# An output projection of f16 halves in three products, its matrix split in the first pair's attention steps

**Profiler page.** How to read it: one execution, slowest core, us unless ns; L and a number is a source line. 1 busy time by engine, 2 the same in 40 slices (tenths; PEclk the granted TensorE clock), 3 DMA queues, 4 the chain that set the end, 5 groups by cost and what they waited for, 6 DMA issues and landing times. The chain is left out here.

```text
span 595.9 us, 16438 instructions; the slowest of 8 cores (591.0 to 595.9 us)
## 1 busy us (share of the span) xinstructions
PE 553.0 (93%) x6614; PEld 426.2 (72%) x6614; DVE 481.1 (81%) x714; ACT 396.7 (67%) x813; POOL 191.6 (32%) x238
## 2 busy tenths in 40 slices
PE   0479999999999999999999999999999999897897
PEld 0345689568857986797589768966896679665796
DVE  7998878787887887798779787988797869777775
ACT  0686676668666856785578567756775677566663
POOL 6103720471056006600750174027204710133132
PEclk9979999999999999999999999999999999999999
DMA  7923631362155115511640264025203664170000
GB/s 187 261 37 87 140 95 29 88 142 66 29 120 118 58 35 123 118 49 42 141 117 25 56 145 120 21 69 135 49 2 82 146 180 153 22 243 2 3 2 10
DMA packets 48491, 52.87 MB, mean 89 GB/s; under 512 B 7584, under 2 KB 35616, under 8 KB 47904
## 3 DMA queue, kind: packets, MB, share of 16 engines
q1 hardware_dynamic: 48416, 51.83, 35.6%
HBM read 23.36 MB, written 0.13 MB: 39 GB/s over the span
## 5 line engine op out<-in xcount | busy, mean ns | idle before, releaser
L675 DVE TENSOR_TENSOR PL<-PR 128x1024 f16<-128x1024 f32 x136 | 166.4, 1228 | 38.6 <-ACT PR L505 37.6
L662 DVE TENSOR_REDUCE maxes<-psS 128x2 f32<-128x1024 f32 x128 | 150.8, 1220 | 32.5 <-PE psS L827 32.5
L505 ACT ACTIVATE PR<-psS 128x1024 f32<-128x1024 f32 x136 | 139.7, 1027 | 42.9 <-PE psS L839 42.8
L388 POOL TENSOR_TENSOR K_lo<-Kf,K_hi 128x512 f16<-128x512 f32 x56 | 64.8, 1157 | 249.9 <-ACT Kf L471 227.6
L395 POOL TENSOR_TENSOR VP<-Vf,VP 128x256 f16<-128x256 f32 x136 | 92.6, 681 | 44.4 <-ACT VP L498 30.6
L742 PE MATMUL psV<-Wqkv_hi,W_mid 128*128 128x128 f16 x1088 | 96.7, 220 | 0.7
L742 PEld LDWEIGHTS psV<-Wqkv_hi,W_mid 128*128 128x128 f16 x1088 | 74.5, 98 | 17.1 <-issue 2.7
L850 PE MATMUL psK<-VP,PR 128*128 128x129 f16 x1088 | 84.9, 221 | 1.3 <-ACT PR L505 1.3
L839 PE MATMUL psS<-QA,KS 128*128 128x256 f16 x544 | 82.3, 274 | 0.9
L839 PE MATMUL psS<-QB,KU 65*128 65x256 f16 x544 | 80.8, 273 | 0.0
L850 PEld LDWEIGHTS psK<-VP,PR 128*128 128x128 bf16 x1088 | 71.6, 98 | 7.8 <-ACT PR L505 3.3
(11 more groups left out here) (273 smaller groups left out, 746.7 us busy)
## 6 DMA issues: line engine op xcount, KB each, us to landing
KS<-K_hi SPq DMA_DIRECT2D x64, 128.0 KB, 2.3
KS<-K_lo SPq DMA_DIRECT2D x64, 128.0 KB, 2.4
KU<-K_hi SPq DMA_DIRECT2D x64, 128.0 KB, 2.4
W_early<-in_experts SPq DMA_DIRECT2D x6, 768.0 KB, 5.9
W_mid<-in_experts SPq DMA_DIRECT2D x6, 768.0 KB, 11.2
W_early<-in_ctx SPq DMA_DIRECT2D x4, 1024.0 KB, 11.5
W_late<-in_experts SPq DMA_DIRECT2D x5, 768.0 KB, 12.2
Wqkv_raw<-in_L_xattn_Wkv SPq DMA_DIRECT2D x16, 128.0 KB, 3.4
```

What stands on the lines that cost most here:

```text
L388: nc.gpsimd.tensor_tensor(K_lo[:, slot, cols], Kf[:, u % 2, 0:unit_width(u)], K_hi[:, slot, cols], ALU.subtract).then_inc(k_lo2, 1)
L505: nc.scalar.activation(PR[:, buf, :], psS[:, buf, :], ACT.Exp, scale=S_SCALE).then_inc(probs, 1)
L662: nc.vector.tensor_reduce(maxes[:, u, 2 * i:2 * i + 2], guesses[:, 2 * i:2 * i + 2, :], AX.X, ALU.max).then_inc(guess_read, 1)
L675: nc.vector.tensor_tensor(PL[:, buf, :], PR[:, buf, :], hi, ALU.subtract).then_inc(rest, 1)
```

**Timings so far.**

- time, median of 3 runs: 601.93 us (601.59 to 680.48)
- profiled execution: its time, span of the slowest core: 597.58 us, 595.9 us
- spans of the 8 cores: 591.0 to 595.9 us
- granted TensorE clock, mean of a core: 0.984 to 0.992
- PE (TensorE matmul) busy: 553.0 us (93%)
- PEld (TensorE weight load) busy: 426.2 us (72%)
- DVE (VectorE) busy: 481.1 us (81%)
- ACT (ScalarE) busy: 396.7 us (67%)
- POOL (GpSimd) busy: 191.6 us (32%)

**Computes.**

```python
def _L0_xattn_ref(x, latents, ln_m_g, ln_m_b, ln_l_g, ln_l_b, Wq, Wkv, Wout):
    heads, dim_head = (16, 64)
    scale = dim_head ** (-0.5)
    x = layer_norm(x, ln_m_g, ln_m_b)
    lat = layer_norm(latents, ln_l_g, ln_l_b)
    q = lat @ Wq
    kv = jnp.concatenate([x, lat], axis=1) @ Wkv
    k, v = jnp.split(kv, 2, axis=-1)
    q, k, v = (split_heads(q), split_heads(k), split_heads(v))
    dots = jnp.einsum('bhid,bhjd->bhij', q, k) * scale
    attn = jax.nn.softmax(dots, axis=-1)
    out = jnp.einsum('bhij,bhjd->bhid', attn, v)
    out = out.transpose(0, 2, 1, 3).reshape(b, m, heads * dim_head)
    return out @ Wout

x = x + _L0_xattn_ref(ctx_1024, _layernorm(x), ...)
x = x + _L0_attn_ref(_layernorm(x), ...)
x = x + _L0_ffn_ref(_layernorm(x), ...)
```

**Change tried.** The matrix of the output projection and the turned outputs are each split into two f16 halves, high and low. Three products (high with high, high with low, low with high) replace one f32 product. ScalarE and VectorE split `Wout` in eight parts, in the first pair's attention steps 2, 3, 5, 6, 8, 9, 11, 12 (VectorE one step later); the halves of part m lie where the raw part m-1 lay, for which the tile has a ninth slot. Each output is split as it is copied: the high half on ScalarE as before, the low half in a new VectorE instruction, in the next pair's step 2. Two expert pieces leave the end of cross-attention; those of self-attention move on by two, and two more are split in the mixture. The last addition also scales.

```diff
@@ -78,7 +78,10 @@
 LAST_STEPS = (4, 5, 6, 7, 8, 9, 11, 12, 13, 14, 15, 16)
-OUTPUT_PIECES = ((8, 0), (8, 1), (8, 2), (8, 3), (9, 0), (9, 1), (9, 2))
+OUTPUT_PIECES = ((8, 0), (8, 1), (8, 2), (8, 3), (9, 0))
+
+WOUT_STEPS = (2, 3, 5, 6, 8, 9, 11, 12)
+O_UP = 16.0
@@ -103,8 +106,11 @@
         CX = experts.early[:, :, :, :, :].rearrange("p x w c n -> p (x w c) n")[:, 0:NT, :]
         O = sb("O", [P, 2, IH, 2 * XDH], F32)
-        OT = sb("OT", [P, INNER // P, NLAT], F32)
-        Wout = sb("Wout", [P, INNER // P, D], F32)
+        OT_hi = sb("OT_hi", [P, INNER // P, NLAT], F16)
+        OT_lo = sb("OT_lo", [P, INNER // P, NLAT], F16)
+
+        Wout = sb("Wout", [P, INNER // P + 1, D], F32)
+        Wo = Wout[:, :, :].bitcast(F16).rearrange("p m (x n) -> p m x n", x=2)
@@ -213,6 +219,9 @@
         o_copied = sem("o_copied")
         o_proj = sem("o_proj")
+        o_low = sem("o_low")
+        wout_hi = sem("wout_hi")
+        wout_lo = sem("wout_lo")
         x_in = sem("x_in")
@@ -312,7 +321,7 @@
             context(2)
             context(3)
-            sp.dma_start(Wout[:, :, :], ins["L0_xattn_Wout"].rearrange("(c p) n -> p c n", p=P)).then_inc(wout_in, 16)
+            sp.dma_start(Wout[:, 1:, :], ins["L0_xattn_Wout"].rearrange("(c p) n -> p c n", p=P)).then_inc(wout_in, 16)
             weights.load(sp, ins)
@@ -480,7 +489,7 @@
             def output_step(m):
                 act.wait_ge(o_turned, m + 1)
-                nc.scalar.copy(OT[:, m, :], psO).then_inc(o_copied, 1)
+                nc.scalar.activation(OT_hi[:, m, :], psO, ACT.Copy, scale=O_UP).then_inc(o_copied, 1)
@@ -530,6 +539,13 @@
                         if p + 1 < PAIRS and s in WEIGHT_STEPS:
                             weight_step(WEIGHT_STEPS.index(s))
+                        if p == 0 and s in WOUT_STEPS:
+                            m = WOUT_STEPS.index(s)
+                            if m == 0:
+                                act.wait_ge(wout_in, 16)
+                            else:
+                                act.wait_ge(wout_lo, m)
+                            nc.scalar.activation(Wo[:, m, 0, :], Wout[:, m + 1, :], ACT.Copy, scale=W_UP).then_inc(wout_hi, 1)
                         if 1 <= p <= experts.EARLY and s in EXPERT_STEPS:
@@ -650,6 +666,11 @@
                 key_step(p, 0)
+            def output_low(m):
+                dve.wait_ge(o_copied, m + 1)
+                nc.vector.scalar_tensor_tensor(OT_lo[:, m, :], psO, O_UP, OT_hi[:, m, :], ALU.mult,
+                                               ALU.subtract).then_inc(o_low, 1)
+
             def main():
@@ -697,6 +718,13 @@
                         if p + 1 < PAIRS and s - 1 in WEIGHT_STEPS:
                             weight_step(WEIGHT_STEPS.index(s - 1))
+                        if p > 0 and s == OUTPUT_STEP + 1:
+                            output_low(p - 1)
+                        if p == 0 and s - 1 in WOUT_STEPS:
+                            m = WOUT_STEPS.index(s - 1)
+                            dve.wait_ge(wout_hi, m + 1)
+                            nc.vector.scalar_tensor_tensor(Wo[:, m, 1, :], Wout[:, m + 1, :], W_UP, Wo[:, m, 0, :], ALU.mult,
+                                                           ALU.subtract).then_inc(wout_lo, 1)
                         if 1 <= p <= experts.EARLY and s - 1 in EXPERT_STEPS:
@@ -722,9 +750,11 @@
                 for x, i in OUTPUT_PIECES:
                     experts.low(nc, dve, x, i)
+                output_low(PAIRS - 1)
                 for i in range(IH):
                     dve.wait_ge(o_proj, i + 1)
-                    nc.vector.tensor_tensor(xs[:, i, :], psS[:, i, 0:D], xs[:, i, :], ALU.add).then_inc(x_done, 1)
+                    nc.vector.scalar_tensor_tensor(xs[:, i, :], psS[:, i, 0:D], 1.0 / (O_UP * W_UP), xs[:, i, :], ALU.mult,
+                                                   ALU.add).then_inc(x_done, 1)
@@ -790,7 +820,7 @@
                             wait_split(pe, u + 1, DC - 1)
                         if u == 1 and p > 1:
-                            pe.wait_ge(o_copied, p - 1)
+                            pe.wait_ge(o_low, p - 1)
                         if u == 2:
@@ -929,22 +959,27 @@
             def output():
-                def output_part(ms):
+                OTs = (OT_hi, OT_lo)
+
+                def output_part(ms, terms=TERMS):
                     for i in range(IH):
                         for m in ms:
-                            last = nc.tensor.matmul(psS[:, i, 0:D], OT[:, m, i * P:(i + 1) * P], Wout[:, m, :],
-                                                    start=(m == 0), stop=(m == OC - 1))
-                            if m == OC - 1:
-                                last.then_inc(o_proj, 1)
+                            for o, w in terms:
+                                last = nc.tensor.matmul(psS[:, i, 0:D], OTs[o][:, m, i * P:(i + 1) * P], Wo[:, m, w, :],
+                                                        start=(m == o == w == 0), stop=(m == OC - 1 and o == 1))
+                        if m == OC - 1 and o == 1:
+                            last.then_inc(o_proj, 1)
                 pe.wait_ge(probs, PAIRS * NS)
-                pe.wait_ge(wout_in, 16)
-                pe.wait_ge(o_copied, OC - 1)
+                pe.wait_ge(wout_lo, OC)
+                pe.wait_ge(o_low, OC - 1)
                 output_part(range(OC - 2))
...
                 output_part(range(OC - 2, OC - 1))
                 pe.wait_ge(o_copied, OC)
-                output_part(range(OC - 1, OC))
+                output_part(range(OC - 1, OC), TERMS[:2])
+                pe.wait_ge(o_low, OC)
+                output_part(range(OC - 1, OC), TERMS[2:])
@@ -1127,12 +1162,12 @@
             nc.scalar.activation(a_spare[:, 0:1], ident[:, 0:1], ACT.Exp)
-            experts.high(nc, act, 9, 3)
+            experts.high(nc, act, 9, 1)
             for c in range(DC):
...
                 nc.scalar.copy(YT[:, c, :], psH[:, c, 0:NLAT]).then_inc(turned_copied, 1)
             for i in range(2):
-                experts.high(nc, act, 10, i)
+                experts.high(nc, act, 9, 2 + i)
             act.wait_ge(weights.loaded, weights.LOADS)
@@ -1165,13 +1200,13 @@
                     copy_step(g - TURN_LAG)
                 if STEPS <= g < STEPS + 2:
-                    experts.high(nc, act, 10, 2 + g - STEPS)
+                    experts.high(nc, act, 10, g - STEPS)
...
             nc.scalar.copy(MT[:, :, :], psH[:, 0, 0:DC * OWN].rearrange("p (c n) -> p c n", c=DC)).then_inc(o_copied, 1)
             for i in range(2):
-                experts.high(nc, act, 11, i)
+                experts.high(nc, act, 10, 2 + i)
@@ -1190,9 +1225,8 @@
             nc.vector.tensor_scalar(side_mask[:, :], side_mask[:, :], A_SCALE, None, ALU.mult).then_inc(side_ready, 1)
             dve.wait_ge(side_ready, 2)
-            experts.low(nc, dve, 9, 3)
-            for i in range(2):
-                experts.low(nc, dve, 10, i)
+            for i in range(3):
+                experts.low(nc, dve, 9, 1 + i)
             dve.wait_ge(weights.loaded, weights.LOADS)
@@ -1231,7 +1265,7 @@
                     copy_step(g - TURN_LAG)
                 if g > STEPS:
-                    experts.low(nc, dve, 10, 1 + g - STEPS)
+                    experts.low(nc, dve, 10, g - STEPS - 1)
@@ -1246,7 +1280,7 @@
                                     ALU.add).then_inc(o_ready, 1)
             for i in range(2):
-                experts.low(nc, dve, 11, i)
+                experts.low(nc, dve, 10, 2 + i)
             dve.wait_ge(xb_ready, 1)
@@ -1432,7 +1466,7 @@
-LATE_PIECES = (0, 0, 2, 2, 1, 2, 2, 1, 2, 2, 2, 2, 2, 2)
+LATE_PIECES = (0, 0, 2, 2, 2, 2, 2, 2, 2, 2, 2, 2, 2, 2)
@@ -1499,7 +1533,7 @@
         Y_DOWN = 1.0 / (HID_UP * W_UP)
-        LATE = [(11, 2), (11, 3)] + [(x, i) for x in range(12, EX) for i in range(experts.pieces(x))]
+        LATE = [(x, i) for x in range(11, EX) for i in range(experts.pieces(x))]
         TURN_OF = [sum(LATE_PIECES[:x]) for x in range(len(LATE_PIECES) + 1)]
```

**Forecast.** The prediction took TensorE to set the pace in the attention steps, with little spare in the engines feeding it. It summed 601.9 + 5.0 - 1.3 + 0.2 to about 605.8 us and predicted 605.6 us, range 601.8 to 608.0.

**After the run.** The edit cost 0.68% of the run time.

The changed kernel takes 605.9 us (median of 8 runs, 604.13 to 607.8) against 601.76 us before: a ratio of 1.0068, 95% interval 1.005 to 1.0086, or 4.1 us more. One execution of the kernel before in each comparison, and one of a kernel further down (the splits alone), was slow, at 665 to 680 us, and the ratios and the medians of the cores' spans leave these out. The spans of the profiled execution are 596.5 to 603.1 us over the cores (591.0 to 595.9 us before). The profile before is of an execution of 597.58 us, faster than the timed ones that it stands for (600.85 to 603.07 us), so a lower clock in the profile after need not be due to the change.

A forecast was written before the change was run, and what follows sets the result against it.

The forecast's parts named there:

- TensorE sets the pace in the attention steps: Attention steps: TensorE works without a gap, 1.58 us a step; ScalarE's exponential is needed about 0.25 us after its end.
- Four stalls of 1.25 us, 5.0 us: First pair, steps 3, 6, 9 and 12: ScalarE waits for VectorE's subtraction, delaying exponential and TensorE 1.25 us each, +5.0 us.
- the strongest way to a shorter time: First pair: later steps take the stall back, leaving only the 1.3 us saved at the end, 600.6 us; no separate chance.
- In the steps with no split directly before, the earlier subtraction is long done: First pair's other split steps: the awaited subtraction is already finished; no stall was counted there.
- The output projection gains 1.3 us: End of cross-attention: TensorE gains about 1.6 us over 16 products, the last output's subtraction gives some back, net -1.3 us.
- The subtraction of each output costs nothing in the later pairs: Every later pair: the added subtraction falls into a light VectorE step and costs about nothing.
- The expert pieces moved into the mixture cost 0 to 0.4 us: Mixture: the two expert pieces moved there add 0 to 0.4 us; the sum uses +0.2 us.
- The sum, +3.9 us: Whole kernel: +5.0 for stalls, -1.3 for the projection, +0.2 on 601.9 us, about 605.8 us, slower by some 0.6%.

The follow-up runs named there:

- the splits alone: The kernel before with only the eight splits of the matrix added, into a small tile that nothing reads, projection still f32: 600.56 us, ratio 1.0095.
- later comparison: The unmodified changed kernel timed once more against the kernel before, on a chip where that took 594.72 us: 598.53 us, ratio 1.0064.

**Why the prediction was right, and which of its sizes were off.**

The main cause of the outcome, 4.1 us more, is the order of the splits, worth 4.6 us; the faster output projection gives 1.5 us back. In the first pair ScalarE may convert a part of `Wout` only after VectorE has subtracted the part before, since the halves lie over its raw numbers, and VectorE does that one step later, behind its own rest of the probabilities. In four of the eight steps that wait holds up the exponential and then TensorE. The first pair grows from 56.6 to 61.2 us. With one more slot in the tile, so that the halves lie over raw numbers two parts back, the same work in the same steps took 56.6 us; with the same waits spread over every second step it took 56.6 us; with all splits in adjacent steps, 66.6 us. The splits without any other part of the change made it 61.2 us (61.0 on two cores). With the splits spread the time was 593.33 us against 594.58 us before, so the rest of the change is a gain.

- *TensorE sets the pace in the attention steps, and ScalarE's exponential is done about 0.25 us before TensorE needs it.* Right in substance: TensorE ran almost without gaps in these steps before (one wait of 0.2 us), and each of the four late exponentials reached it. The 0.25 us run up to the moment at which TensorE begins to load the weights for the product, 86.46 us in the row below (core 0, before); the product itself begins 0.1 us later, at 86.56 us.

```profile
86.46 0.55 PEld L850 LDWEIGHTS psK<-VP,PR 128*128 128x128 bf16 x8
```

- *Four stalls of 1.25 us, 5.0 us.* The mechanism and the number of stalls were right, the size was not: 4.6 us. VectorE's part was about right. The forecast has it end 1.57 us after the rest begins (the two durations that it names, 1.22 and 0.42 us, add up to 1.64); ScalarE's conversion began 1.59 us after it (85.37 to 86.96 us on core 1). But the forecast lets the exponential begin when the conversion's 0.41 us have passed, and it began after 0.33 us (86.96 to 87.29). And the stall was counted from the start of the weight load, not of the product. At the first stall TensorE's step took 2.66 us in place of 1.58, 1.08 us more; the other three stalls were about 1.17 us each. The later steps took none of it back, which the forecast named as the strongest way to a shorter time.
- *In the steps with no split directly before, the earlier subtraction is long done.* Not quite: ScalarE still waited in three of them, 0.4 us at a time, inside time that it had to spare.
- *The output projection gains 1.3 us: TensorE 1.6 us over 16 products, less a little for the new subtraction of the last output.* It gained 1.5 us (8.16 to 6.65 us, on all cores): 1.3 us in the first 12 products and 0.2 us in the last four, where the last output is turned, copied and subtracted. Start to start, an f32 product took 0.44 us ((511.11 - 505.85) / 12), as forecast, though 5.42 / 12, by which the forecast went, is 0.45; the three f16 matmuls that replace it took 0.33 us ((514.34 - 510.41) / 12), 0.11 us each. By these prices 16 products gain about 1.8 us; the 1.6 us do not follow from them. The Trainium skill, page "FP8 and Floating Point Precision", section "TensorE Precision Notes", says that a true f32 product makes four passes through the array. The trace agrees: the f32 product takes as long as four of the f16 matmuls, of which the change makes three.
- *The subtraction of each output costs nothing in the later pairs.* Right: 57.0 us for each, before and after, on cores at full clock.
- *The expert pieces moved into the mixture cost 0 to 0.4 us.* Wrong in sign, though small: on the cores at full clock the mixture took 45.04 to 45.11 us before, and 44.90 to 45.06 us in a second profile of the changed kernel, taken in a later comparison. Why it became no longer, no run shows.
- *The sum, +3.9 us.* The terms as measured give 4.6 - 1.5 - 0.1 = +3.0 us, and in the later comparison the fastest core moved by +2.95 us. The measured time moved by 4.1 us (ratio 1.0068, 1.005 to 1.0086), and by 3.8 us in the later comparison. That the forecast of 605.6 us (0.2 us below its own sum) came so near to 605.9 us is in part luck: terms that were 0.9 us too high made up for about 1 us that was not forecast at all, as the slowest core moved more than the fastest. A lower granted clock is seen in the first profile of the changed kernel (second pair 58.3 us at a mean clock of 0.97 on core 1), but it is not shown to be the cause of that 1 us: against the later comparison the kernel before was slower in the first by 7.0 us (601.76 and 594.72) and the changed one by 7.4 us (605.9 and 598.53). In the later one the slowest core moved by 3.65 us in the median, with no such stretch inside the pairs of the profile. There the cores differ mostly by a wait for an expert's load in the last pair, which was there before as well; why it spread the cores more with the change, if it did, is not settled.

**What to carry to other kernels.**

When a split or conversion writes over its own source one slot away, count how many engine steps lie between the reader and the next writer: here the reader ran one step later, so the second of two splits in adjacent steps put VectorE's whole step into ScalarE's path, and one more slot of 1 KB a partition, or a step in between, made the same work free. The Trainium skill, page "Perfetto Trace Analysis", section "Optimization Strategy", says that a gap which repeats on the engine that should be saturated can mean that there is too little room (SBUF or PSUM) for the next tile, a matter of the buffer count. The trace agrees: four nearly equal gaps of TensorE went with one added slot, first pair 61.2 to 56.6 us. A gain at one place (-1.5 us in the projection) is worth its price only if the work that it moves elsewhere really fits, and that is a question of order, not of free busy time alone.

**What the runs showed that was not expected.**

The last pair is the most uneven stage: before its first output product it took 58.25 to 60.45 us over the cores of the kernel before. Cores 0 to 3 took 59.2 us or more, at a granted clock of 0.98 in this stage (1.00 on cores 4 to 7). The waits of the last pair (440 to 516 us) tell why cores at full clock differ. In the second profile of the changed kernel, core 4:

```profile
ACT W_early L1448 <- DMA W_mid<-in_experts: 2.0, 1, 2.0
```

Core 2 of the same execution has no such wait and ends 1.6 us earlier (593.9 against 595.5 us). ScalarE meets a load of an expert that has not landed, and how late it is differs from core to core: the four cores that waited 1.6 to 2.0 us for it took 59.3 to 59.8 us for this stage, the four that waited 0.6 us or not at all 58.25 to 58.3 us. As the slowest core sets the time, this hides a good part of small gains: with one more slot in the tile the fastest core gained 1.7 us (591.0 us before, 589.3 us with it, medians of the runs) and the time only 0.9 us (ratio 0.9992, 0.9978 to 1.0006), an interval that includes no gain at all.
